# Weaving a gate and bias stage into the tail of the stage before it, in the buffers of its solver

**Profiler page.** How to read it: one execution, slowest core, us unless ns; L and a number is a source line. 1 busy time by engine, 2 the same in 40 slices (tenths; PEclk the granted TensorE clock), 3 DMA queues, 4 the chain that set the end, 5 groups by cost and what they waited for, 6 DMA issues and landing times. The chain is left out here.

```text
span 1412.2 us, 23886 instructions
## 1 busy us (share of the span) xinstructions
PE 1209.1 (86%) x7228; PEld 582.6 (41%) x7228; DVE 948.9 (67%) x1375; ACT 714.3 (51%) x1338; POOL 200.2 (14%) x264
## 2 busy tenths in 40 slices
PE   3889979798327888799999899999999999999943
PEld 2778867687217777322222222222222222222232
DVE  3533545444443555688888788887888878888845
ACT  2333433332011111277777777777777767777710
POOL 3130211310152333200000000000000000000032
PEclk7899989898558888799999999999999999999975
DMA  4030001010135000003111111111102110211001
GB/s 110 10 79 11 21 11 44 1 23 1 23 44 43 0 0 0 20 15 33 34 22 14 34 33 22 13 33 36 21 15 33 34 25 12 33 34 22 13 4 30
DMA packets 114768, 35.45 MB, mean 25 GB/s; under 512 B 101235, under 2 KB 114467, under 8 KB 114646
## 3 DMA queue, kind: packets, MB, share of 16 engines
q1 hardware_dynamic: 114646, 33.93, 13.5%
HBM read 29.09 MB, written 4.81 MB: 24 GB/s over the span
## 5 line engine op out<-in xcount | busy, mean ns | idle before, releaser
L1352 DVE TENSOR_REDUCE mxp<-ps 128x1 f32<-128x1024 f32 x524 | 623.2, 1221 | 119.0 <-PE ps L1234 118.8
L1335 ACT ACTIVATE prob<-ps 128x512 f32<-128x512 f32 x1024 | 533.0, 605 | 177.6 <-PE ps L1244 177.5
L1244 PE MATMUL ps<-qb,kb 75*128 75x512 bf16 x1027 | 319.9, 388 | 7.4 <-ACT prob L1335 3.9
L1283 PE MATMUL ps<-prob,vh 128*32 128x512 f32 x2048 | 274.3, 608 | 0.0
L1232 PE MATMUL ps<-kb,qb 64*128 64x512 bf16 x524 | 205.2, 392 | 24.2 <-DVE mxp L1352 16.9
L1234 PE MATMUL ps<-ks,qs 64*128 64x512 bf16 x524 | 205.2, 392 | 0.0
L1232 PEld LDWEIGHTS ps<-kb,qb 64*128 64x128 bf16 x524 | 48.4, 92 | 337.0 <-issue 244.0
L1244 PEld LDWEIGHTS ps<-qb,kb 75*128 75x128 bf16 x1027 | 76.0, 97 | 160.6 <-ACT prob L1335 74.7
L910 ACT COPY lv<-ps 128x512 f32<-128x512 f32 (+1 forms) x96 | 52.8, 550 | 107.1 <-PE ps L460 107.0
L1422 POOL CAST nms<-nmT 16x128 bf16<-16x128 f32 x17 | 4.8, 283 | 706.6 <-DVE nmT L1358 706.6
L719 DVE TENSOR_TENSOR xs<-ps,xs 128x512 f32<-128x512 f32 x48 | 33.0, 687 | 68.4 <-PE ps L460 68.1
(11 more groups left out here) (270 smaller groups left out, 1258.5 us busy)
## 6 DMA issues: line engine op xcount, KB each, us to landing
qb<-qk_parts SPq DMA_DIRECT2D x162, 32.0 KB
kb<-qk_parts SPq DMA_DIRECT2D x162, 32.0 KB
qs<-qk_parts SPq DMA_DIRECT2D x144, 32.0 KB
ks<-qk_parts SPq DMA_DIRECT2D x144, 32.0 KB
qk_parts<-qkparts SPq DMA_DIRECT2D x16, 192.0 KB, 2.4
bias<-rel_table SPq DMA_DIRECT2D x16, 120.0 KB
w1e<-in_ffn_w SPq DMA_DIRECT2D x8, 176.0 KB, 2.7
w3e<-in_ffn_w SPq DMA_DIRECT2D x8, 176.0 KB, 2.7
```

What stands on the lines that cost most here:

```text
L1244: return mm(ps[:, EB + (j * NU + u) % ER, :], kb[j][0:KR, kt * P:(kt + 1) * P], qb[j][0:KR, q0:q0 + 512], start=True, stop=True)
L1283: ins = mm(ps[32 * n:32 * n + VW, OB, :], vh[:, j, kt, :], prob[:, v % RING, n, :], start=(v % HV == 0), stop=(v % HV == HV - 1))
L1335: nc.scalar.activation(prob[:, u // QUAD % RING, u % QUAD, :], ps[:, EB + (j * NU + u) % ER, :], ACT.Exp).then_inc(*act_s.ends(f"e{j}.{u}"))
L1352: return v.tensor_reduce(mxp[:, h % 2, f, pair:pair + 1], ps[:, bank:bank + 2, :].rearrange("p a t -> p (a t)"), AX.X, ALU.max)
```

**Old kernel.**

- median of the timed runs: 1412.1 us (1411.68, 1412.1, 1420.85)
- the profiled execution: 1414.2 us, its span 1412.2 us
- mean granted TensorE clock: 0.911
- busy: PE, PEld, DVE, ACT, POOL: 1209.1, 582.6, 948.9, 714.3, 200.2 us
- memory stage: from 0 to 403 us
- gate and bias stage: from 403 to 576 us
- attention, then output: from 576 us to the end

**Computes.**

```python
x = L0_attn_x                                   # (1, 2048, 128)
xn = _layernorm(x)
s = _L0_attn_ref(xn, ...)                       # the memory: a gated scan over the rows
g = _silu(_L0_ffn_ref(xn, w1, w3, w2))          # 8 experts
x = x + s * g
xn = _layernorm(x)
s = _L1_attn_ref(xn, ...)                       # attention + relative position bias, below
g = _silu(_L1_ffn_ref(xn, w_up, w_down))        # the "gate", below
return x + s * g

def _encoder_block(...):
    att = jnp.einsum('nqd,nkd->nqk', qm, km)
    att = jax.nn.softmax(att, axis=-1)          # the kernel subtracts each row's largest score, found by a first search
    batch_pos = jnp.transpose(jnp.tile(single, (1, 1, d_batch)), (2, 0, 1))   # the bias
    att_out = jnp.einsum('nqk,nkd->nqd', att + batch_pos, vm)
    ...

def _ternary_linear(x, w):
    alpha = jnp.mean(jnp.abs(w))
    w_t = jnp.sign(w) * (jnp.abs(w) > 0.5 * alpha)
    rms = jnp.sqrt(jnp.sum(x * x, -1, keepdims=True)) / jnp.sqrt(d)
    return jnp.einsum('bsd,fd->bsf', x / (rms + EPS), w_t)
_L1_ffn_ref = _ternary_linear(gelu(_ternary_linear(x, w_up)), w_down)
```

**Modification.** The block of the gate and bias stage is gone. Its work, cut into pieces ("gates" 44, "pad" and "bias" 20, "peak" 32), is put on the memory stage's list by `tail_order`: behind each of the last 16 steps (5 chain steps, 11 output steps) come two or three gate pieces of an earlier group, a bias piece of an earlier group and, from the third step on, one piece of the search; the last group's gate and bias and the other 18 pieces of the search follow behind. The gate has one PSUM bank instead of five, the bias one, and the search two: a "peak" is two score matmuls of 512 columns and one reduction over 1024 columns, and it waits for the reduction before it. The new buffers, and the rows of heads 0 and 1, lie where the solver's buffers were, so the "tail" piece waits for the last level on every engine. Head 0's rows for the search are loaded once the last experts are done; head 0's others and head 1's after the last chain step. Rows of ones come by DMA from memory instead of by a memset. Several temporaries of the output steps are written in place. In `memory_order` the setup of the next pair or group lies one to two levels earlier, and the output steps one to two levels earlier, too. The attention and the output blocks are otherwise the same.

```diff
+PEAKS = 2 * NC
+GATES = ("mean", "unit1", "turn", "up0", "up1", "up2", "up3", "square", "sum", "down", "gate")
+def tail_order():
+    chain = []
+    for k in range(5):
+        chain += [[(f"out{8+k}", NG - 2)] if k < 3 else [], [("chain", NG - 1, 1, k)]]
+    chain = [a + b for a, b in zip(chain[::2], chain[1::2])] + [[(f"out{k}", NG - 1)] for k in range(11)]
+    gates = [("gates", g, n) for g in range(NG) for n in range(len(GATES))]
+    biases = [piece for g in range(NG) for piece in [("pad", g)] + [("bias", g, i) for i in range(GT)]]
+    peaks = [("peak", n) for n in range(PEAKS)]
+    order = [("tail",)]
+    for n, pieces in enumerate(chain):
+        order += pieces
+        left = max(len(gates) - len(GATES), 0)
+        for _ in range(min(2 if n % 8 else 3, left)):
+            order.append(gates.pop(0))
+        if len(biases) > GT + 1:
+            order.append(biases.pop(0))
+        if n >= 2:
+            order.append(peaks.pop(0))
+    while gates or biases or peaks:
+        for left in (gates, biases, peaks, peaks):
+            if left:
+                order.append(left.pop(0))
+    return order
...
 def memory_order():
     order = [("loads",)]
-    order += [(piece, 0) for piece in ("stats", "alpha0", "norm", "feat", "alpha1", "hid", "kq", "nu", "unit", "path")]
+    order += [(piece, 0) for piece in ("stats", "alpha0", "norm", "feat", "alpha1", "hid", "kq", "nu", "unit")]
     order += [(f"setup{n}", 0, 0) for n in range(3)]
+    order.append(("path", 0))
     for g in range(NG):
         for k in range(LEVELS):
             order += [("level", g, 0, k, 0), ("level", g, 0, k, 1), ("experts", g, k)]
+            if g and k < 5:
+                order.append(("chain", g - 1, 1, k))
             if g >= 2 and k < 3:
                 order.append((f"out{8+k}", g - 2))
-            if g and k < 5:
-                order.append(("chain", g - 1, 1, k))
             if g == 0 and k < 4:
                 order.append((f"tern{k}",))
-            if g and k == 6:
-                order.append(("out0", g - 1))
-            if k >= 4:
-                order.append((f"setup{k-4}", g, 1))
-            if g + 1 < NG and k >= 5:
-                order.append((("stats", "norm")[k - 5], g + 1))
+            if g and k >= 5:
+                order.append((f"out{k-5}", g - 1))
+            if 3 <= k < 6:
+                order.append((f"setup{k-3}", g, 1))
+            if g + 1 < NG and k >= 4:
+                order.append((("stats", "norm", "feat")[k - 4], g + 1))
         for k in range(LEVELS):
             order += [("level", g, 1, k, 0), ("level", g, 1, k, 1)]
-            if g + 1 < NG and k < 6:
-                order.append((("feat", "hid", "kq", "nu", "unit", "path")[k], g + 1))
-            if g:
-                order.append((f"out{k+1}", g - 1))
+            if g + 1 < NG and k < 4:
+                order.append((("hid", "kq", "nu", "unit")[k], g + 1))
             if 1 <= k < 6:
                 order.append(("chain", g, 0, k - 1))
-            if g + 1 < NG and k >= 5:
-                order.append((f"setup{k-5}", g + 1, 0))
+            if g and k < 5:
+                order.append((f"out{k+2}", g - 1))
+            if g + 1 < NG and k >= 4:
+                order.append((f"setup{k-4}", g + 1, 0))
+            if g and k == 6:
+                order.append(("out7", g - 1))
         if g + 1 < NG:
-            order.append(("setup2", g + 1, 0))
-    for k in range(5):
-        if k < 3:
-            order.append((f"out{8+k}", NG - 2))
-        order.append(("chain", NG - 1, 1, k))
-    order += [(f"out{k}", NG - 1) for k in range(11)]
-    return order
-def memory_and_ffn_phase(nc, ctx, sb, sem, banks, c, w, keep, state, nlast, d):
+            order.append(("path", g + 1))
+    return order + tail_order()
...
-        for g in range(2, NG):
-            expert_weights(g)
-            store_parts(g - 2)
-        store_parts(NG - 2)
-        store_parts(NG - 1)
+        expert_weights(2)
+        store_parts(0)
+        expert_weights(3)
+        sp.wait_ge(parts_stored, 64)
+        store_parts(1)
+        sp.wait_ge(*pe_m.at(f"down{NG-1}"))
+        load_rows(sp, keep, 0, 0, False, peak_loaded)
+        sp.wait_ge(zero_stored, 48)
+        store_parts(2)
+        sp.wait_ge(*pe_m.at(f"kd{NG-1}.{GT-1}"))
+        sp.wait_ge(*dve_m.at(f"w{NG-1}.{GT-1}"))
+        for j in range(2):
+            sp.dma_start(keep["kb"][j][ROWS:KR, :], keep["ones_row"]).then_inc(ones_placed, 16)
+        load_rows(sp, keep, 0, 0, True, keep["qk_loaded"][0])
+        for twin in (False, True):
+            load_rows(sp, keep, 1, 1, twin, keep["qk_loaded"][1])
+        store_parts(3)
+        sp.wait_ge(ones_placed, 32)
+        sp.wait_ge(peak_loaded, ROW_LOADS[False])
+        sp.sem_inc(keep["qk_loaded"][0], ROW_LOADS[False])
+        for n in range(2):
+            sp.wait_ge(keep["qk_loaded"][n], HEAD_LOADS)
         sp.wait_ge(parts_stored, 64 * NG)
         sp.wait_ge(bias_loaded, 16 * NC)
-        sp.wait_ge(zero_stored, 32)
...
+            if piece[:2] == "up":
+                k = int(piece[2:])
+                if k == 0:
+                    pe.wait_ge(*dve_m.at(f"xqT{g}"))
+                else:
+                    pe.wait_ge(*act_m.at(f"up{k-1}{g}"))
+                mm(GATE[:], wu[:, k, :], xqT[:], start=True, stop=True).then_inc(*pe_m.ends(f"up{k}{g}"))
...
+        def peak(n):
+            f, pair = divmod(n, 2)
+            if n == 0:
+                pe.wait_ge(peak_loaded, ROW_LOADS[False])
+            else:
+                pe.wait_ge(*dve_m.at(f"pk{n-1}"))
+            for half_ in range(2):
+                k0 = pair * 1024 + half_ * 512
+                ins = mm(PEAK[:, half_, :], keep["qb"][0][0:ROWS, f * P:(f + 1) * P], keep["kb"][0][0:ROWS, k0:k0 + 512], start=True, stop=True)
+            ins.then_inc(*pe_m.ends(f"pk{n}"))
...
+            v.tensor_reduce(keep["mxp"][:, 0, f, pair:pair + 1], PEAK.rearrange("p a t -> p (a t)"), AX.X, ALU.max).then_inc(*dve_m.ends(f"pk{n}"))
...
+        def bias_matrices(g, i):
+            n = g * GT + i
+            if n >= 2:
+                settled(pe_m, f"bias{(n-2)//GT}.{(n-2)%GT}")
+            p_.tensor_tensor(tm[:, i % 2], bias[:, n, :].unsqueeze(2).broadcast_to((P, NM, DH)),
+                             mask[:].unsqueeze(1).broadcast_to((P, NM, DH)), ALU.mult).then_inc(*pool_m.ends(f"tm{g}.{i}"))
 
...
+        for j in range(2, HPT):
+            sp.dma_start(kb[j][ROWS:KR, :], keep["ones_row"]).then_inc(ones_placed, 16)
...
-        minus_largest(0, QB).then_inc(first["dve"], 1)
+        minus_largest(0, 2).then_inc(first["dve"], 1)
```

More of the change, by code:

```diff
@@ L139, in memory_and_ffn_phase, with early @@
     TILES = [(0, 1), (2, 3)]
+    banks = [ps[:, i, :] for i in range(8)]
+    bias, mask = keep["bias"], keep["mask"]
+    solve = ExitStack()
+    def early(name, shape, dt):
+        return solve.enter_context(nc.sbuf_tensor(name, shape, dt, side="right"))
+    w1e = early("w1e", [P, EPG, FF], F32)
+    w3e = early("w3e", [P, EPG, FF], F32)
+    w2e = early("w2e", [P, EPG, len(FCH), D], F32)
+    np_ = early("np_", [P, GT, 2, 2, P], F32)
+    xs = early("xs", [P, GT, 2, 2, 2, DS], F32)
+    kd2 = early("kd", [P, 2, GT, 2, DS], F32)
     stats0 = sb("stats0", [P, GT, 6], F32)
@@ L215, in memory_and_ffn_phase @@
+    wsum = early("w_sum", [P, 2], F32)
+    thr = early("thr", [P, 2, 2], F32)
+    pw = early("pw", [P, 2, P + 1], F32)
+    toep = early("toep", [P, 2, P], F32)
+    scratch = early("scratch", [P, P], F32)
     zero = sb("zero", [P, 6 * P], BF16)
+    one = sb("one", [3 * NC, P], BF16)
     wu, wd = keep["wu"], keep["wd"]
-    flat = srcc[:].rearrange("p t s d -> p (t s d)")
-    wpos, wneg = flat[:, 0:F2], flat[:, F2:2 * F2]
+    wpos, wneg = qkf[:, 0, :], qkf[:, 1, :]
+    solve.close()
+    heads = [{name: whole.enter_context(nc.sbuf_tensor(f"{name}{j}", [P, T], BF16, side="right")) for name in ("qb", "kb", "qs", "ks")} for j in range(2)]
@@ new lines, in memory_and_ffn_phase, with late @@
+    for name in ("qb", "kb", "qs", "ks"):
+        keep[name] = [heads[j][name] for j in range(2)]
+    def late(name, shape, dt):
+        return ctx.enter_context(nc.sbuf_tensor(name, shape, dt, side="right"))
+    tm = late("tm", [P, 2, NM, DH], F32)
+    vpad = late("vpad", [P, GT, P + 2 * (FAR - 1)], F32)
+    ppad = late("ppad", [P, GT, P + FAR], F32)
+    spad = late("spad", [P, GT, P + FAR], F32)
+    xsq = late("xsq", [P, GT, D], F32)
+    ssx = late("ssx", [P, GT], F32)
+    rmx = late("rmx", [P, GT], F32)
@@ L296, in names @@
                 found += TERN[kind][int(piece[4:])]
+            elif piece == "tail":
+                found += {"dve": ["cleared"]}.get(kind, [])
+            elif piece == "gates":
+                found += [f"{n}{at[0]}" for n in GATE_STEPS[GATES[at[1]]].get(kind, [])]
+            elif piece == "pad":
+                found += {"dve": [f"pad{at[0]}", f"scan{at[0]}", f"suf{at[0]}"]}.get(kind, [])
+            elif piece == "bias":
```

(105 more changed lines are left out.)

422 lines of the change are left out of this document (154 added, 268 removed).

**Outcome.** New time over old: 1.0126, so slower.

| | before | after |
|---|---|---|
| median | 1411.94 us | 1432.56 us |
| ratio, 95% interval | | 1.0126, 1.0076 to 1.0177 |
| last level of the solve starts | 341.9 us | 314.9 us |
| attention starts (its first reduction) | 576.5 us | 583.1 us |
| tail: from the one to the other | 234.6 us | 268.2 us |

A forecast was written before the change was run, and what follows sets the result against it. The prediction took TensorE to set the pace in the memory and gate stages, with a hole between them to fill. Sum: 1412 - 40 (woven tail) - 5 (earlier setup) = 1367 us, range 1346 to 1388.

The forecast's parts named there:

- a hole of 85 us: From 345 to 430 us TensorE is busy 32.1 us; putting the gate stage's work there was to gain 47 to 57 us.
- the 86% of its neighbours: TensorE's busy share if woven, making 345 to 577 us last about 175 to 185 us instead of 232.
- less 12 us: Charge on the woven tail for the gate's one bank, the serial last searches and GpSimd's mask products, leaving about 40 us.
- The search costs only in the drain: The last 18 searches run one at a time, about 2 us each, some 40 us, beside only the last group's gate and bias.
- GpSimd's mask products may disturb the output steps: GpSimd's 16 mask products of 3.5 us now lie beside the critical output steps; part of a joint 12 us charge.
- The gate's single bank: Each gate matmul waits for the eviction before it; part of a joint 12 us charge.
- The earlier setup: In the levels, wins back part of TensorE's 17.2 + 7.4 us of waits for setup: about 5 us.
- The attention should not change: The attention after the tail was given no change in time in the sum.
- The strongest way to a slower kernel: Engines in lockstep, exposed handovers, mask products delaying output steps: tail 250 us, about 1425 us; slower by over 1% 0.02.

**Why the prediction was wrong.**

The kernel took 1432.56 us where 1367 us were forecast. It is slower because moving the gate, bias and search into the list of the memory stage lengthened the stretch from the last solver level to the attention from 234.6 to 268.2 us, and the attention and output from 835.7 to 850.1 us, while the reordered levels gave back 27.0 us. Two causes of the longer tail are shown: GpSimd's mask products (30.6 us of tail less with the products cut to one of 15 offsets, which leaves out most of the bias) and a search piece that stands behind a bias product in the common list (23.4 us less with the two swapped); together they take 44.9 us off, down to the tail of the old gate block behind the new level order (223.6 us).

1. *TensorE sets the pace, and between the stages is a hole of 85 us with 32 us of its work.* Right as a reading of the kernel before: it was busy 159.7 of 235 us in the tail.

2. *The woven tail runs TensorE at the 86% of its neighbours, less 12 us.* This is the step that failed: it was busy 64% (172.4 of 268 us). The forecast took 40 us off the tail of 234.6 us, which makes about 195 us; measured were 268.2 us, 74 us more, while the levels gave 22 us more than forecast and the attention took 14 us more, which makes the error of 66 us. The 86% was a property of the old loop, in which TensorE waited little (13.1 us for `xq` and 2.4 us for `xqT` in 147 us), and it did not go with the work when the work was cut anew. A kernel in which the new pieces stand behind the memory stage's last steps, with nothing woven, shows it: its tail is 273.1 us. The weave was worth 5 us, and the new cut and order of the work cost several times that. Against the old gate block behind the new level order the woven tail is 44.6 us longer, of which 16.5 us are TensorE's own busy time, at a mean granted clock of 0.73 instead of 0.78, and 28.1 us are idle time.

3. *The search costs only in the drain, some 40 us for its last 18 pieces.* Too narrow. Every search piece stood behind a bias product, and the vector engine, which walks the same list, could not go on to the next output and gate steps until the product was through: 103.1 us of its waits were for the search matmuls, 43.8 us with the order swapped. With each search put ahead of the bias product beside it the tail was 244.8 us, 23.4 us shorter, and the kernel 1412.33 us.

4. *GpSimd's mask products may disturb the output steps, a few of the 12 us.* Right mechanism, wrong size. With the products cut to one of their 15 offsets (most of the bias is left out) the tail was 237.6 us, 30.6 us shorter. They cost in two ways: TensorE waited 17.7 us for them, because GpSimd walks the same list and got to them late (0.3 us in the body of the old stage), and beside them vector operations of 0.4 to 0.9 us took 3.7 to 7.5 us. The rows of the kernel before had shown the second (3.65 us for a 512-column product), and I priced it as a nuisance rather than per collision. Cutting them took 11.8 us from the first and 12.3 us from TensorE's waits for the vector engine; the other 7.0 us were TensorE's busy time. With both edits, products cut and search first, the tail was 223.3 us. That the woven tail, even so, only equals the 223.6 us of the old block behind the new level order says that more than these two stands between it and a gain. TensorE is still busy in 166.9 us of it, against 155.9 us in the old block, and still waits 23.6 us for `xq` and `xqT`, gate steps placed right behind what they need. That these could be moved to gain was not tried.

5. *The gate's single bank.* Charged with part of the 12 us; TensorE waited 3.9 us for its evictions.

6. *The earlier setup wins about 5 us.* Right sign, a fifth of its size: with the new level order alone the kernel took 1384.73 us, ratio 0.9822. I gave the waits of 6.9 us for `np_` to the first group and took them as fixed, which was a wrong reading: in the trace before they lie at 184 and 270 us, in later groups, and the first group's are no longer than 1.7 us. The waits for `np_` fell from 17.2 to 3.6 us over all four groups and those for `kqT` from 7.4 to 0.7 us, some 20 us. The sum also had no term for the clock: TensorE was busy 7.8 us less for the same instructions, at a mean of 0.98 instead of 0.91. Behind the levels this order shortened the tail by 11.0 us, too. This part of the change is a clear gain, and the other part, 48 us between the two kernels, more than ate it.

7. *The attention should not change.* Wrong by 14.4 us; without it the kernel would have been some 7 us slower, 0.5%. At the loop's three returns ScalarE now idled 16.9 us instead of 6.5 us before its table load, with no engine that it waited for; 24 empty instructions ahead of that loop brought this to 7.9 us, the attention and output to 843.2 us and the kernel to 1424.22 us. So where ScalarE's code lay, moved by a program changed elsewhere, cost about half. The slower row loads did not: with their order put back the time stayed at 1431.91 us, and a head away from the returns takes 46.2 us in every kernel. The other half goes with the clock: the kernel before keeps the granted clock of 1.00 after two of the three returns, and every other kernel falls to 0.50 after all three, for 6.8 or 10.2 us. The kernel with the old gate stage and the new level order has no longer idle times of ScalarE, but its three heads across the returns take 156.6 us together, against 149.8 us before and 162.8 us in the changed kernel, and its attention and output 843.7 us. Why the clock falls in one kernel and not in the other stays open.

The strongest way to a slower kernel that the prediction named, engines in lockstep through the list and mask products over the output steps, with a tail of 250 us and a kernel of 1425 us, comes nearest to what happened. The mask products and the exposed handovers are shown; that the coupling of the pieces to the steps costs is not, because without the weave the tail was no shorter (273.1 us). A kernel slower by over 1% was given two chances in a hundred.

**What to carry to other kernels.**

A tuned loop's busy share belongs to the places of its pieces, not to its work: when work is cut into new pieces, price each handover in the new order, and ask for every engine that walks a common list what it stands behind. Put a short matmul that another engine waits for ahead of the long product beside it: two swapped lines gave 23.4 us here. Long GpSimd products belong where they are early and away from vector work that others wait for; here only cutting them was measured, not moving them. And split a change that has two parts: here one part alone was worth 1.8%, and both together cost 1.3%. When a stage whose code is the same takes longer, compare it turn by turn with the granted clock beside it: here 13.0 of the 14.4 us lay at three returns of a loop.

**What the runs showed of the hardware.**

- Beside GpSimd's mask products of 3.5 us the vector engine's operations between SBUF buffers lasted until the product ended or longer: 3.88 instead of 0.69 us, 3.72 instead of 0.42 us, and 7.47 instead of 0.88 us beside two of them. Reductions out of PSUM kept their 1.22 us in the whole stretch (1212 to 1226 ns for all 32, some of them beside a mask product). The Trainium skill (SBUF — State Buffer, Who interferes with whom) says that a GpSimd operation that reads SBUF can exclude a vector `copy`, `tensor_scalar` or product of two SBUF inputs, that the second to be issued waits until the first has finished, and that reductions on trn2 never do. The rows agree with it: the copy to `vpad` ended at 400.70 us, the two mask products at 400.42 us.
- Where a loop's code lies changed the time of its returns: about 5.6 us of ScalarE's idle time in each of three returns, 2.6 us with 24 more instructions ahead of the loop. At each return the trace has packets of 16,384 bytes in a queue of the kind "instruction". In the changed kernel the second of them starts before ScalarE's table load (789.3, 982.5 and 1174.6 us) and lands within 0.5 us of the load's start (table loads at 790.33, 983.05 and 1175.77 us); with the 24 instructions the table load comes first (789.47, 979.05 and 1170.85 us) and that packet starts 1.7 to 2.5 us later. For which engine a packet is, the trace does not say. The Trainium skill (Runtime: NRT & Kernel Launch, Instruction fetch mechanics) says that instructions come by DMA in blocks of 256 (16 KiB), and that a taken branch to a target outside the two blocks held waits for a fetch. The size of the packets and the run with 24 more instructions fit that, but do not prove it.
- DMA packets of the same rows were slower with the row buffers in their new place and the loads in their new order (load queue 13.5% to 20.1% of the engines' span), and putting the order back took away more than half of that; putting it back did not move the time.
